# Down weights turned to float16 in DRAM ahead of use, and the end of the first down projection reordered

**Trace summary.** The page is one execution under the profiler, slowest core; times in us unless marked ns, Lnnn a source line. Parts: engine busy times, 40 slices in busy tenths (PEclk is TensorE's granted clock), DMA queues, the critical chain, the costliest instruction groups (busy, mean ns, idle before and its releaser), DMA issues.

```text
span 2760.0 us, 41263 instructions; the slowest of 8 cores (2736.6 to 2760.0 us)
## 1 busy us (share of the span) xinstructions
PE 2663.6 (97%) x14092; PEld 1270.6 (46%) x14092; DVE 1504.8 (55%) x2589; ACT 883.2 (32%) x1190; POOL 324.4 (12%) x382
## 2 busy tenths in 40 slices
PE   5999999999999999999999999998899999999997
PEld 2555555555554444444444444443344444444443
DVE  3677676666665000665556564445555555665454
ACT  3444443333332112222222234332222222234332
POOL 1222223222232000000000000000000000000000
PEclk9999999999999999999999999999999999999999
DMA  9511116602313443555556549997544445438995
GB/s 191 116 45 53 50 52 111 108 15 75 84 36 69 124 115 100 90 84 87 92 86 105 91 74 167 158 171 191 106 92 88 83 90 113 83 68 159 178 182 135
DMA packets 74106, 283.82 MB, mean 103 GB/s; under 512 B 8624, under 2 KB 16944, under 8 KB 54960
## 3 DMA queue, kind: packets, MB, share of 16 engines
q0 software_dynamic: 27792, 172.04, 37.6%
q1 hardware_dynamic: 46112, 109.13, 14.2%
HBM read 409.14 MB, written 44.04 MB: 164 GB/s over the span
## 4 chain that ended last, share of the span: by engine, by line
PE 80%; DMA 10%; DVE 5%; issue 2%; ACT 2%; SPq 1%; DVEq 0%; POOL 0%; ACTq 0%; POOLq 0%
PE pb L710 38%; PE pb L536 19%; PE pb L795 11%; PE pb L657 8%; DMA ein_x<-xT 6%; DMA wsl<-wv 2%; DVE bnst L898 1%; DMA xr<-xn_sp 1%; DMA ein_s<-s_sp 1%; PE pb L599 1%; DMA wdr<-wd 1%; PE pb L570 1%; PE pb L547 1%; ACT wdr L1434 0%; PE pb L579 0%
## 5 line engine op out<-in xcount | busy, mean ns | idle before, releaser
L536 PE MATMUL pb<-wsl,xnT 128*128 128x512 bf16 x3072 | 701.1, 382 | 12.2 <-DMA wsl<-wq 6.3
L536 PEld LDWEIGHTS pb<-wsl,xnT 128*128 128x128 f16 x3072 | 293.0, 98 | 336.0 <-issue 21.6
L710 PE MATMUL pb<-xt,raw 128*128 128x512 f16 x1408 | 332.3, 379 | 1.7 <-ACT gset L1412 1.7
L1110 DVE TENSOR_TENSOR glow<-pb,glow 128x512 f32<-128x512 f32 x88 | 60.9, 692 | 370.1 <-PE pb L710 370.1
L1110 DVE TENSOR_TENSOR gset<-pb,gset 128x512 f32<-128x512 f32 x176 | 121.4, 690 | 211.7 <-PE pb L710 148.5
L710 PEld LDWEIGHTS pb<-xt,raw 128*128 128x128 f16 x1408 | 137.6, 98 | 168.3 <-issue 2.8
L795 PE MATMUL pb<-gu,wdr 128*128 128x512 bf16 x968 | 213.2, 379 | 0.0
L1434 ACT ACTIVATE wdr<-wdr,nzero 128x2816 f16<-128x2816 f16 x64 | 167.6, 2636 | 85.8 <-DMA wdr<-wd 85.8
L710 PE MATMUL pb<-xr,raw 128*128 128x512 f16 x704 | 169.2, 384 | 16.4 <-DVE raw L1071 13.4
L657 PE MATMUL pb<-yto,wob 128*128 128x512 bf16 x768 | 177.7, 382 | 0.2 <-issue 0.2
L404 POOL DMA_DIRECT2D raw<-wgu x86 | 46.3, 539 | 1066.4 <-DVE wsum L1104 517.2
(11 more groups left out here) (134 smaller groups left out, 3452.3 us busy)
## 6 DMA issues: line engine op xcount, KB each, us to landing
raw<-wgu POOLq DMA_DIRECT2D x88, 1024.0 KB, 9.2
wdr<-wd POOLq DMA_DIRECT2D x64, 704.0 KB, 12.5
xb<-x SPq DMA_DIRECT2D x16, 1024.0 KB, 6.5
s_sp<-sst SPq DMA_DIRECT2D x16, 1024.0 KB, 8.3
ein_s<-s_sp SPq DMA_DIRECT2D x64, 256.0 KB, 10.7
ein_x<-xT SPq DMA_DIRECT2D x64, 256.0 KB, 12.4
yT<-eg SPq DMA_DIRECT2D x64, 256.0 KB, 8.9
wsl<-wk POOLq DMA_DIRECT2D x8, 1024.0 KB, 16.3
```

The source lines that it names most:

```text
L536: mm = e.matmul(pb[i][:], xcols(k, c), wsl[slot][:, k * 512:(k + 1) * 512], start=(k == 0), stop=(k == KT - 1))
L710: mm = e.matmul(bank[:], wt[:, a + k * 128:a + (k + 1) * 128], x[:, b + k * step:b + k * step + 512], start=(first and k == 0), stop=(k == ...
L1110: e.tensor_tensor(etiles(m)[t][:], bank[:], etiles(m)[t][:], ALU.add).then_inc(signal, 1)
```

**Timings so far.**

| | us |
|---|---|
| three timed runs, lowest, median, highest | 2761.49, 2961.78, 3137.28 |
| the profiled execution | 2761.87 |
| its span (slowest core; the other cores 2736.6 to 2758.7) | 2760.0 |
| TensorE busy | 2663.6 (97%) |
| VectorE busy | 1504.8 (55%) |
| ScalarE busy | 883.2 (32%) |
| GpSimd busy | 324.4 (12%) |

**Computes.**

```python
# x: (8, 2048, 2048) float32; attention: 16 heads of 128; FFN: 5632 hidden
xn = layernorm(x)
# gated linear recurrence per head, S (128 x 128) and z (128)
q, k, v = xn @ Wq, xn @ Wk, xn @ Wv
q, k = elu(rope(q)) + 1, elu(rope(k)) + 1
b = clip(sigmoid(xn @ Wg + bg), 0.8, 0.9995)
S = S * b + k v^T;  z = z * b + k;  y = (q S) / (q . z + 1e-6)
s = y @ Wo + bo
# quantised FFN: int32 weights 0..255, zero point 128, a scale for each output
lin(a, w, sc) = a @ ((w - 128) * sc).T
f = lin(silu(lin(xn, wq_gate, s_gate)) * lin(xn, wq_up, s_up), wq_down, s_down)
out = x + s * silu(f)
```

**Patch.** The down weights get a float16 copy in DRAM. GpSimd issues 16 transfers from DRAM to DRAM that fill it, four at steps of the projections and twelve behind the loads of the output weights, and the down stages read the copy. At the change of halves the last two pairs of s and x get buffers of their own, the zero point of block NB + 1 moves from VectorE to ScalarE, the last products and VectorE's operations stand in another order, and one zero pass of ScalarE comes earlier.

```diff
+CAST = [36, 39, 42, 45]
+    wdc = ext("wdc", [NP, 2, 128, 4 * KQ * 128], F16, "Internal")
+    ein_l = [at(f"ein_l{i}", 128, 512, F32, BASE + 139264 + i * 2048) for i in range(4)]
...
+        def zero_off(m):
+            if m == NB + 1:
+                return zero_act, 1
+            return zero_ve, m + 1 - (m > NB)
+        def ein_of(n):
+            if n in (30, 31):
+                i = 2 * (n - 30)
+                return ein_l[i], ein_l[i + 1], (el_in[i], 16), (el_in[i + 1], 16)
+            k = 16 * (n // 2 + 1 - (n > 31))
+            return ein_s[n % 2], ein_x[n % 2], (es_in[n % 2], k), (ex_in[n % 2], k)
... GpSimd
+                    if w in CAST:
+                        i = CAST.index(w)
+                        e.dma_start(wdc[i // 2, i % 2, :, :], wd_h[i // 2, i % 2, :, :]).then_inc(wdc_out, 16)
...
                     e.dma_start(wob[dt % 4][:], wo_h[dt, :, :]).then_inc(wo_in[dt % 4], 16)
+                    e.dma_start(wdc[dt // 2, dt % 2, :, :], wd_h[dt // 2, dt % 2, :, :]).then_inc(wdc_out, 16)
...
                 def down_weights(tp, s):
+                    if tp == 0 and s == 0:
+                        e.wait_ge(wdc_out, 16 * 2 * NP)
-                        e.dma_start(wdr[s % 2][:, c:c + 2 * KQ * 128], wd_h[s // 2, s % 2, :, c:c + 2 * KQ * 128]
+                        e.dma_start(wdr[s % 2][:, c:c + 2 * KQ * 128], wdc[s // 2, s % 2, :, c:c + 2 * KQ * 128]
...
-                        e.wait_ge(mul_ve, 2 * DT)
+                        e.wait_ge(mul_ve, 2 * DT - 2)
                         ffn_weights(NB + 2)
... SyncE
-                        if i < 2 * DT:
-                            dt, c0 = out_at(n)
+                        if i < 2 * DT and n not in (30, 31):
                             if n >= 2:
                                 e.wait_ge(add_ve, n - 1)
+                            ein_load(n)
...
                                 e.dma_start(xr[1][:, k0 * LH:k1 * LH], xn_sp[:, k0 * LH:k1 * LH]).then_inc(sem_in, 16)
+                            e.wait_ge(d_mm[6], 14)
+                            ein_load(30)
+                            ein_load(31)
... TensorE
-                    for p, s in ((5, 14), (4, 14), (5, 15), (4, 15), (6, 14), (6, 15), (7, 14), (7, 15),
+                    for p, s in ((5, 14), (4, 14), (6, 14), (5, 15), (4, 15), (6, 15), (7, 14), (7, 15),
... VectorE
-                        if i < NB - 1:
+                        if i < NB - 1 and m != NB:
                             zero_point(m + 1)
...
-                        if i < NB - 1:
+                        if i < NB - 1 and m != NB:
                             sum1(m + 1)
...
+                    add_s_x(n)
                     if tp == 0:
                         e.wait_ge(xb_in, 32)
                         x_sum(1, 1)
-                    else:
-                        add_s_x(n)
-                        add_s_x(n + 1)
+                    add_s_x(n + 1)
+                    if tp == 0:
+                        add_s_x(n + 2)
                     combine(tp, d, c11, 2, c11)
                     if tp == 0:
                         sum2(NB)
+                        add_s_x(n + 3)
                         x_sum(1, 2)
-                        add_s_x(n)
                         sum3(NB)
                         sum4(NB)
+                        sum1(NB + 1)
+                        e.wait_ge(add_ve, 2 * DT)
                         x_sum(1, 3)
-                        add_s_x(n + 1)
-                    add_s_x(n + 2)
-                    add_s_x(n + 3)
+                    else:
+                        add_s_x(n + 2)
+                        add_s_x(n + 3)
... ScalarE
                         if m == NB:
-                            e.wait_ge(add_ve, 2 * DT)
+                            e.wait_ge(raw_in[1], 16 * 16)
+                            e.activation(raw(m + 1)[:], raw(m + 1)[:], AF.Identity, bias=nzero[:]
+                                         ).then_inc(zero_act, 1)
+                            e.wait_ge(add_ve, 2 * DT - 2)
...
                         down_silu(tp, d, 0, 1)
+                        if d == NP - 2:
+                            down_zero(tp, 15, 0)
                         down_silu(tp, d, 1, 5)
                         down_silu(tp, d, 2, 6)
                         down_silu(tp, d, 3, 7)
-                    down_zero(tp, 15, 0)
                     down_zero(tp, 15, 1)
```

More of the change, by code:

```diff
@@ L218, in build_program @@
         raw_in, zero_ve, prep_ve = sems("raw_in", 3), sem("zero_ve"), sem("prep_ve")
+        zero_act, el_in = sem("zero_act"), sems("el_in", 4)
         p1_mm, p2_mm, p3_mm, p4_mm = sem("p1_mm"), sem("p2_mm"), sem("p3_mm"), sem("p4_mm")
@@ L227, in build_program @@
         plain_mm = sem("plain_mm")
+        wdc_out = sem("wdc_out")
         d_mm = {p: sem(f"d{p}_mm") for p in range(1, 8)}
@@ L450, in rope_load, with ein_load @@
                     e.dma_start(rope[u % 2][:], rope_h[c * 128:(c + 1) * 128, :]).then_inc(rope_in[u % 2], 16)
+                def ein_load(n):
+                    dt, c0 = out_at(n)
+                    ts, tx, (s_in, _), (x_arrived, _) = ein_of(n)
+                    e.dma_start(ts[:], s_sp[dt, :, c0:c0 + 512]).then_inc(s_in, 16)
+                    e.dma_start(tx[:], xT_h[dt * 128:(dt + 1) * 128, c0:c0 + 512]).then_inc(x_arrived, 16)
                 x_load(0)
@@ L497, in _ @@
                         n = tp * 2 * DT + i
-                        if i < 2 * DT:
-                            dt, c0 = out_at(n)
+                        if i < 2 * DT and n not in (30, 31):
                             if n >= 2:
                                 e.wait_ge(add_ve, n - 1)
-                            e.dma_start(ein_s[n % 2][:], s_sp[dt, :, c0:c0 + 512]).then_inc(es_in[n % 2], 16)
-                            e.dma_start(ein_x[n % 2][:], xT_h[dt * 128:(dt + 1) * 128, c0:c0 + 512]
-                                        ).then_inc(ex_in[n % 2], 16)
+                            ein_load(n)
                         if tp == 0 and i == 29:
@@ L730, in p1 @@
                     i = m % NB
-                    e.wait_ge(zero_ve, m + 1)
+                    e.wait_ge(*zero_off(m))
                     if i >= 3:
@@ L1165, in add_s_x @@
                     t = eg[eg_of(n)]
+                    ts, tx, s_there, x_there = ein_of(n)
                     e.wait_ge(silu_act, n + 1)
-                    e.wait_ge(es_in[n % 2], 16 * (n // 2 + 1))
-                    e.tensor_tensor(t[:], t[:], ein_s[n % 2][:], ALU.mult).then_inc(mul_ve, 1)
-                    e.wait_ge(ex_in[n % 2], 16 * (n // 2 + 1))
+                    e.wait_ge(*s_there)
+                    e.tensor_tensor(t[:], t[:], ts[:], ALU.mult).then_inc(mul_ve, 1)
+                    e.wait_ge(*x_there)
                     e.wait_ge(mul_ve, n + 1)
-                    e.tensor_tensor(t[:], t[:], ein_x[n % 2][:], ALU.add).then_inc(add_ve, 1)
+                    e.tensor_tensor(t[:], t[:], tx[:], ALU.add).then_inc(add_ve, 1)
                 def stored(t, tp, d):
```

**Outcome.** The kernel now needs 0.71% more time.

The kernel became slower by 0.7%: 2783.28 us in the median (2781.97 to 2784.42), with a ratio to the kernel before of 1.0071, interval 1.0055 to 1.0087. The profiled execution took 2783.21 us with a span of 2781.6 us. The cores of a die are sometimes slowed together, whatever the kernel; all ratios here leave such executions out, so a ratio can differ from that of two medians.

The account below looks back on a forecast made before the run. TensorE was taken as nearly always busy in the touched stages, so only its waits could be won. Gains 9 + 8 + 3 + 3 less 3 for lag and issues made 20 us off 2761: 2741 us, range 2717 to 2770.

Parts of the forecast that it names:

- the price of one piece: Output projection: one piece writes 1.44 MB at the software queue's 6.0 us per MB, so 8.7 us.
- just over full: Output projection: 8.7 us per piece plus 5.8 us of other DMA work, 14.5 us per 13.9 us tile; 3 us charged.
- the whole lead of three tiles: Output projection: weights run three tiles ahead, so almost no wait; in the slower case the lead absorbs 41 us.
- 23 us from the end of the first down and the lighter transfers: Gains: 9 zero point, 8 sums of down weights, 3 rate of matmuls, 3 second down.
- The wait for the zero point: Change of halves: ScalarE takes over the zero point, the 13.4 us wait shrinks to about 4, gain 9 us.
- the 2.9 us for the reloaded x: Change of halves: TensorE's 2.9 us wait for the reloaded x was to stay.
- The waits for sums of down weights: First down: 12.2 us of waits shrink by some 8, through an extra part ahead, earlier zeroing and float16 sources.
- where the smaller reads act alone: Second down: a gain of 3 us from the smaller float16 reads alone.
- the halved reads: Down stages: float16 sources halve what is read for a transfer of 12.5 us median, part of the 8 us gain.
- The strongest way to slower: Output projection: pieces cost twice as much, output weights arrive 70 us late, about 2811 us; slower by over 2% had 0.06.

**Why the prediction was wrong.**

The main cause of the measured outcome is that twelve transfers that turn the down weights from int32 to float16, DRAM to DRAM, were put behind the loads of the output weights, in a stage where they fill the 16 DMA engines. (The sixteen such transfers are called pieces here. Core 5 was the slowest core of the profiled execution before and after.) The output projection grew from 224.6 to 270.9 us on core 5. With all sixteen pieces in the projections the kernel took 2746.8 us instead of 2783.3, 0.8% faster than before instead of 0.7% slower; with six in the output projection it took 2744.4.

**The step that failed is the price of one piece.** The prediction took the float16 bytes written and the average of the software queue, 172 MB in 37.6% of 2760 us, 6.0 us per MB, so 8.7 us per piece, and got 8.7 + 5.8 = 14.5 us of DMA work per output tile of 13.9 us: "just over full", with a loss of 3 us. With six pieces left there a piece cost 13.9 us of the engines. 13.9 + 5.8 is 19.7 us per tile, and that is the pace that the kernel took once the lead (output weights are loaded three tiles ahead) was used up. GpSimd issues each load of output weights when a tile is done (start us, us):

```profile
983.32 0.53 POOL L420 DMA_DIRECT2D wob<-wo  x1 [12.78 <-PE pb L688]
983.85 0.51 POOL L421 DMA_DIRECT2D wdc<-wd  x1
1004.09 0.53 POOL L420 DMA_DIRECT2D wob<-wo  x1 [19.73 <-PE pb L688]
1004.61 0.51 POOL L421 DMA_DIRECT2D wdc<-wd  x1
1024.27 0.53 POOL L420 DMA_DIRECT2D wob<-wo  x1 [19.15 <-PE pb L688]
1024.79 0.51 POOL L421 DMA_DIRECT2D wdc<-wd  x1
1042.34 0.53 POOL L420 DMA_DIRECT2D wob<-wo  x1 [17.05 <-PE pb L688]
1042.87 0.51 POOL L421 DMA_DIRECT2D wdc<-wd  x1
1062.62 0.53 POOL L420 DMA_DIRECT2D wob<-wo  x1 [19.24 <-PE pb L688]
```

From 983.32 to 1062.62 us are four tiles, 19.8 us each.

Why the price was off is explained only in part. The transfers behind that average all read twice what they write (float32 or int32 in, two bytes out), but write to SBUF, so each MB of output costs DRAM 2 MB; a piece that also writes to DRAM costs it 3. By DRAM bytes the average is 3.0 us per MB, an estimate of 13.0 us for a piece (4.32 MB), and of 8.6 us for a plain float16 copy from DRAM to DRAM (2.88 MB). Measured were 13.9 us, and 9.6 us for such copies in the same places, which cost no time of the kernel. In the quieter projections, 480 to 870 us, the sixteen pieces cost 10.8 us each (DMA busy 264 us against 91 without them, each on that run's slowest core). So a price per written byte can't be carried from one kind of transfer to another. Whether the memory, the engines or the conversion itself sets the 13.9 us isn't told apart by these runs, since the plain copies change both the bytes read and the conversion. The Trainium skill, "HBM Reference", in the section "Specifications (TRN2)", gives a core some 358 GB/s when both cores of a pair stream; an estimate by that figure is 4.32 MB / 0.358 = 12.1 us for a piece and 8.0 us for a plain copy. The measured 13.9 and 9.6 lie 15 to 20% above both, in nearly the same ratio, and the 10.8 us of the projections below the first; memory as the limit isn't shown.

**The lead was worth less than counted.** The prediction counts the lateness as what twelve tiles lack, less the whole lead of three tiles. At the measured price that is 12 x 5.8 = 70 us less 42, so 28 us. The stage lost 46.3. The 42 us of lead are not free for pieces: the kernel's own loads and stores take 5.8 us of each tile of it too. With 42 - 3 x 5.8 = 24 us the same sum leaves some 46 us, an estimate. The trace shows the same: the first wait comes at the ninth tile, and from there eight tiles went by at the pace of the transfers, each some 5.8 us too long, 46 us. With 28 us in the place of its 3, the prediction's sum would have come to 2766 us, inside its range; with 46 to 2784 us, where 2783.3 was measured. That this comes so near is partly luck, as the gains on core 5 were 27.7 us and not 23, and projections and tail cost 3 us.

**The slower matmuls hid behind the stall.** In TensorE's own time the 46 us are 30.5 us of waits and 15 us of slower matmuls: 673 in 156.83 us is 233 ns each, against 181 us for 840 or 215 ns before, in the same stretch, which is 18 ns x 844 matmuls from 910 to 1138 us = 15 us. The prediction had nothing for these. They come after the waits (start us, us, and in brackets the wait before):

```profile
999.93 2.75 PE L688 MATMUL pb<-yto,wob 128*128 128x512 bf16 x12
1002.52 1.03 PE L688 MATMUL pb<-ys,wob 128*128 128x512 bf16 x4
1007.13 5.28 PE L688 MATMUL pb<-yto,wob 128*128 128x512 bf16 x12 [3.59 <-DMA wob<-wo]
1012.21 1.16 PE L688 MATMUL pb<-ys,wob 128*128 128x512 bf16 x4
1013.20 2.75 PE L688 MATMUL pb<-yto,wob 128*128 128x512 bf16 x12
```

Twelve matmuls take 5.28 us after a wait of 3.59 us and 2.75 us otherwise. The windows of some 5 us behind this wait and behind the one that ended at 1065.37 us show the granted clock (third value from the end), 0.50 and 1.00 of full speed, the lower and the higher of its two levels, 1.2 and 2.4 GHz:

```profile
1007.13:1012.25 5.12, 5.12 (x13) 1.82 (x14) 0.00 (x0) 0.00 (x0) 0.00 (x0) 0.50 0.78 86
...
1065.37:1070.37 5.00, 5.00 (x24) 2.29 (x25) 0.00 (x0) 0.69 (x1) 0.00 (x0) 1.00 0.83 95
```

The Trainium skill, "TensorE: Matmul & The Clock Gate", in the section "Wait — 56ns, not 53.3ns?", gives 426.7 ns for such a matmul at 1.2 GHz and 215.7 ns at 2.4 GHz; the trace agrees, with 423 ns (5.08 us from 1007.13 to 1012.21 for twelve) and with 181 us / 840 = 215 ns in the steady stage before.

Seven of the eight waits on core 5 were followed by such slow matmuls, one, of 3.30 us, was not. It tells what the slow matmuls cost:

```profile
1046.41 4.44 PE L688 MATMUL pb<-yto,wob 128*128 128x512 bf16 x12 [4.61 <-DMA wob<-wo]
...
1065.37 2.75 PE L688 MATMUL pb<-yto,wob 128*128 128x512 bf16 x12 [3.30 <-DMA wob<-wo]
...
1085.08 5.28 PE L688 MATMUL pb<-yto,wob 128*128 128x512 bf16 x12 [5.73 <-DMA wob<-wo]
...
1104.58 4.44 PE L688 MATMUL pb<-yto,wob 128*128 128x512 bf16 x12 [2.63 <-DMA wob<-wo]
```

Behind the fast tile TensorE waited longest, 5.73 us, and the next tile started 19.7 us after it; between the other tiles it is 19.0 to 20.2 us. So the transfers set the pace, and a slow matmul only took the place of waiting. Only the last tile, with no wait behind it, could lengthen the stage by its slower matmuls, by 1 to 2 us.

**The gains were there.** Forecast were 23 us from the end of the first down and the lighter transfers. The first down, the second gate/up and the second down gave 27.7 us on core 5, and 8.3 us on core 0, whose first down had been short already (278.1 us to 277.0, 547.2 to 546.1, 276.5 to 270.4). For the whole kernel, with the copies made where they don't stall, the win was 0.8%. That the sum came near is in part luck, as the next three steps show.

**The wait for the zero point** was forecast to fall from 13.4 to some 4 us, a gain of 9. It fell to 5.7 us, and that is the order's work: over the eight cores it was 11.4 to 15.2 us before, 13.7 to 17.0 with the copies and the old order, at most 10.8 with the new order and no copies, and at most 12.0 in the runs with order and copies. But 3.0 us for a result of ScalarE and 1.2 us of smaller waits came new right behind it, and the 2.9 us for the reloaded x became 3.4. Together TensorE's waits there fell from 16.3 to 13.3 us, so the gain was 3 us of the 9.

**The waits for sums of down weights** were forecast to fall by 8 of 12.2 us in the first down, and went away. With them went a wait of 3.9 us for a result of VectorE, which the prediction didn't count:

```profile
PE pb L795 <- DVE eg L1160: 3.9, 1, 3.9
```

The reason was mixed: with the order alone 7.9 us of waits for the sums remain on core 5, with the copies alone 4.3 us on every core, and it takes both to be rid of them. The lighter transfers land sooner, in 5.6 us in the median, where it was 12.5:

```profile
wdr<-wdc POOLq DMA_DIRECT2D x64, 704.0 KB, 5.6
```

**The second down** was credited with 3 us "where the smaller reads act alone". It gained 5.0 us, but for another reason: with the order alone it took 270.3 to 272.3 us over the eight cores, with the copies alone 276.5 to 277.3, before 276.4 to 277.3. A wait of 4.3 us for sums of down weights stands in it on every core before and with the copies alone, and is at most 1.7 us with the order. The reordered last products and the earlier zero pass of ScalarE stand in both halves of the code, and were read as belonging to the first alone; which of the two does it wasn't tried.

**The copies hardly pay at all.** The prediction counted the halved reads as a gain. The kernel reads the same 409 MB in sum. With the copies alone, all made in the projections, the ratio was 1.0012 (0.9962 to 1.0062); with order and copies 0.9924 (0.9898 to 0.9949); with the order alone 0.9928 (0.9901 to 0.9955). They do take away the long first downs: the longest of eight cores was 293.6 us before and 302.0 with the order alone, and 277.5 to 283.4 with order and copies. But the projections end some 7 us later where all pieces stand in them, and what is left doesn't show clear of the intervals.

**The strongest way to slower** was the one that came: pieces at twice the price would lose 70 us and end at 2811 us. The price was 1.6 times (13.9 / 8.7). The prediction named the mechanism and gave it too little weight, and its range ended at 2770 us.

**What to carry to other kernels.**

Work that is moved into another stage has to be priced by the bytes read and written and against what that stage's DMA engines have free; at 14.5 of 13.9 us by an average of other transfers there was no room for an error in the price. A stage with buffers loaded ahead can have a threshold: six transfers cost nothing here and twelve cost 46 us, so the number per stage is the thing to vary. The lead hides only what the stage's own transfers leave free in it, here by estimate 24 of 42 us. When a change holds several parts, each should be built alone: here the reordering carried the gain, and the copies carried the loss. And stages are best compared over all cores: on one core alone a difference can be that of the core.

**What the runs showed of the hardware.**

- DMA engines at a share of 1.0 for 150 us did not slow TensorE at all while the loads were still ahead (2748.3 us against 2746.8 without the copies); the share alone doesn't tell a stall from a full but sufficient pipe. What differed was the pace of transfers against the pace of tiles.
- In the 5 us behind each of the eight waits for output weights (2.5 to 5.7 us long, core 5) the granted clock was 0.50 to 0.67 seven times and 1.00 once, after a wait of 3.30 us, while shorter waits, of 2.47 and 2.63 us, were followed by 0.67 and 0.66. The time from tile to tile was 19.0 to 20.2 us either way.
- The engines moved 197 to 217 GB/s with plain copies from DRAM to DRAM and 156 to 164 GB/s with the turning ones, at the same share of 1.0; these columns count bytes written, since the queue shows 195 MB where it showed 172, 23 MB for sixteen pieces of 1.44 MB.
- A small load of 64 KB in the projections, the rope table, made VectorE of core 5 wait 11.4 us once, with all pieces turned in the projections; its median landing is 1.8 us before and 3.5 us in that run. Which transfer beside it held it up wasn't tried.
